# Trains of unread bf16 matmuls in four stages of a one-core decoder kernel

## The diff under test

A helper `keep_warm` issues `count` matmuls of 128x512 in bf16 into a bank whose contents are not in use. It is called ahead of the wait of each weighing but the first in the sigmoid attention (2 matmuls each, 14 per chunk), in the bitnet stage ahead of the wait of the third and fourth hidden block (3 each, 6 per chunk), ten times at planned times between the projections and the output projection of the rwkv stage (3 each, 30 per chunk), and in the fp4 stage ahead of the waits of each of its four gate blocks and of its four transposes back (3 each, 24 per chunk). That is 74 matmuls per chunk and 296 in all.

```diff
--- before.py
+++ after.py
@@ -348,6 +348,13 @@
         at += n
     assert at <= room.shape[1], at
     return out
+
+
+def keep_warm(nc, P, bank, count):
+
+
+    for _ in range(count):
+        nc.tensor.matmul(bank, P.ident_bf[:], P.causal8[:], start=True, stop=True)
 
 
 class Norm(Stage):
@@ -750,6 +757,8 @@
 
         def weigh(n):
             t, a = n // 2, n % 2
+            if n:
+                keep_warm(nc, P, ps[:, V], 2)
             pe.wait_ge(S["expd"], self.at("expd", n + 1))
             if n == 0:
                 pe.wait_ge(S["v_out_dve"], self.at("v_out_dve", 1))
@@ -1163,6 +1172,7 @@
                 pe.wait_ge(S["turned_out"], self.at("turned_out", 1))
                 pe.wait_ge(P.ready["bitnet"], 2)
             if j >= 2:
+                keep_warm(nc, P, ps[:, 3], 3)
                 pe.wait_ge(S["conved"], self.at("conved", j - 1))
             nc.tensor.matmul(ps[:, 1 + j % 2], P.w1q[:, 128 * j:128 * j + 128], xq_t, start=True, stop=True)\
                 .then_inc(S["hid"], 1)
@@ -1307,6 +1317,11 @@
             nc.tensor.matmul(ps[:, j], P.r_w[:, j, 0], feat, start=True, stop=False)
             nc.tensor.matmul(seq3(ps[:, j])[:, :, 1:64], P.r_w[:, j, 1], seq3(feat)[:, :, 0:63], start=False, stop=True)\
                 .then_inc(S["proj"], 1)
+        for k in range(10):
+            yield self.start + 2.6 + 2.0 * k
+            if k == 0:
+                pe.wait_ge(S["x_out"], self.at("x_out", 0))
+            keep_warm(nc, P, ps[:, 3], 3)
         yield self.start + 23.0
         pe.wait_ge(S["mixed"], self.at("mixed", 1))
         pe.wait_ge(S["x_out"], self.at("x_out", 0))
```

## The computation

```
x = _layernorm(x + part(x, ctx))
# layer 0: rotary attention, quaternion Fourier attention, 8 small experts
# layer 1: gated scan, masked cross-attention, bitnet feed-forward (8-bit quantised, conv, silu)
# layer 2: rwkv mixer, sigmoid cross-attention, fp4 feed-forward (block-quantised, gated silu)
# layer 3: attention, relu cross-attention, 16 routed experts of width 512
```

## Baseline

| what | before |
|---|---|
| time, median of 3 runs | 1593.25 us (1589.05 to 1601.78) |
| time of the profiled execution | 1611.03 us |
| its span in the profile | 1609.2 us |
| mean granted TensorE clock | 0.773 |
| PE (matmul) busy | 1205.4 us, 75% |
| DVE (VectorE) busy | 829.1 us, 52% |
| ACT (ScalarE) busy | 643.2 us, 40% |
| from 0 to 1160 us: PE, DVE busy | 869.83 us, 665.31 us |

### One profiled run, no edit

How to read it: one execution, slowest core, us unless ns; L and a number is a source line. 1 busy time by engine, 2 the same in 40 slices (tenths; PEclk the granted TensorE clock), 3 DMA queues, 4 the chain that set the end, 5 groups by cost and what they waited for, 6 DMA issues and landing times. The chain is left out here.

```text
span 1609.2 us, 26075 instructions
## 1 busy us (share of the span) xinstructions
PE 1205.4 (75%) x9501; PEld 879.6 (55%) x9501; DVE 829.1 (52%) x2415; ACT 643.2 (40%) x1189; POOL 231.3 (14%) x394
## 2 busy tenths in 40 slices
PE   5879697755777988876887576778896977868692
PEld 2536454433454555554554244545576867857692
DVE  5762657683546545445467745464533352433423
ACT  3232146244332534312354362144432645535372
POOL 1000000000000010100000000000001343524443
PEclk7586689666768979857697676589955988979797
DMA  9991000000000000000000000000001626345372
GB/s 351 378 391 42 1 1 1 1 1 1 1 1 1 2 8 1 8 0 1 0 1 1 0 1 1 0 1 2 1 8 47 193 71 192 107 147 149 92 221 71
DMA packets 67436, 100.49 MB, mean 62 GB/s; under 512 B 8747, under 2 KB 30763, under 8 KB 66926
## 3 DMA queue, kind: packets, MB, share of 16 engines
q1 hardware_dynamic: 59662, 87.96, 17.1%
q0 software_dynamic: 4480, 9.30, 1.7%
q10 hardware_dynamic: 3168, 1.57, 0.3%
HBM read 54.38 MB, written 44.41 MB: 61 GB/s over the span
## 5 line engine op out<-in xcount | busy, mean ns | idle before, releaser
L384 POOL TENSOR_SCALAR var<-moments 128x4 f32<-128x4 f32 x44 | 11.3, 257 | 1094.1 <-DVE moments L372 1094.1
L594 DVE TENSOR_REDUCE arena<-ps 128x8 f32<-128x512 f32 x128 | 87.6, 684 | 117.2 <-PE ps L492 114.1
L1901 PE MATMUL ps<-e_w,e_h_t 128*128 128x144 f32 (+1 forms) x992 | 144.0, 290 | 0.0
L665 ACT ACTIVATE arena<-arena 128x512 f32<-128x512 f32 x128 | 80.6, 631 | 157.5 <-DVE arena L597 154.4
L1885 PE MATMUL ps<-e_x_t,e_w 128*128 128x128 f32 x992 | 138.4, 285 | 0.0
L2141 DVE COPY e_x_t<-ps 128x128 f32<-128x128 f32 x124 | 36.0, 291 | 185.0 <-PE ps L1877 179.9
L1901 PEld LDWEIGHTS ps<-e_w,e_h_t 128*128 128x128 f32 x992 | 129.4, 194 | 0.1
L1885 PEld LDWEIGHTS ps<-e_x_t,e_w 128*128 128x128 f32 x992 | 128.9, 202 | 0.5 <-DVE e_x_t L2141 0.4
L524 PE MATMUL ps<-v_pairs,arena 128*64 128x18 f32 x2048 | 92.5, 227 | 28.2 <-DVE arena L608 22.9
L1959 ACT ACTIVATE e_h_t<-ps 128x512 f32<-128x512 f32 x124 | 74.0, 597 | 98.8 <-PE ps L1885 96.8
L524 PEld LDWEIGHTS ps<-v_pairs,arena 128*64 128x64 f32 x2048 | 80.7, 156 | 53.5 <-issue 49.0
(11 more groups left out here) (433 smaller groups left out, 2329.3 us busy)
## 6 DMA issues: line engine op xcount, KB each, us to landing
rows<-zero SPq DMA_DIRECT2D x128, 260.0 KB, 8.0
e_w<-in_w SPq DMA_DIRECT2D x124, 256.0 KB
e_x<-rows SPq DMA_DIRECT2D x124, 65.0 KB
w_exp<-in_w SPq DMA_DIRECT2D x1, 4096.0 KB, 19.6
rows<-e_y,e_place POOLq DMA_INDIRECT x93
w_exp<-in_cols SPq DMA_DIRECT2D x1, 1328.0 KB, 13.2
w_exp<-in_cols SPq DMA_DIRECT2D x1, 1152.0 KB, 8.6
xt_all<-in_xt SPq DMA_DIRECT2D x4, 256.0 KB
```

The source lines that it names most:

```text
L594: own.after(nc.vector.tensor_reduce(mx[:, n % 2], sc, AX.X, ALU.max))
L665: nc.scalar.activation(prob[:, n % 2], prob[:, n % 2], ACT.Exp, scale=scale).then_inc(S["expd"], 1)
L1901: mm = nc.tensor.matmul(ps[:, Y + s % 2, first:NE + D], self.h_t[:, s % 3, 128 * j:128 * j + 128], self.w2[:, s % 4, j, first:], start=(j ...
```

## Forecast, written ahead of the run

VectorE was taken as the bound where rwkv and bitnet overlap, TensorE at clock 0.50 where sigmoid attention and fp4 follow. Gains of 5.7 and 1.8 us made 7.5 per pass, 15 in two: 1593 - 15 = 1578 us, range 1545 to 1615.

## Timing with the edit

Run time went up by 0.69%.

| | before | after |
|---|---|---|
| median time, 42 runs each | 1601.18 us | 1608.86 us |
| ratio, after to before | | 1.0069, 95% interval 1.0048 to 1.0091 |
| span of the profiled execution | 1609.2 us | 1608.4 us |
| mean granted TensorE clock of it | 0.773 | 0.811 |
| PE busy | 1205.4 us | 1246.5 us |

The kernel became slower by 0.7%, that is 0.0069 x 1601 = 11.0 us. The ratio leaves out the seven longest of the 42 runs of the kernel before as disturbed (and the ratios of the first four experiments eleven of 35), so it is larger than the quotient of the two medians; over all runs the means are 1609.2 and 1600.4 us, 8.8 us apart.

What follows compares the result with a forecast made beforehand.

Steps and rivals of the forecast that it cites:

- VectorE is the bound where rwkv and bitnet overlap, so trains there win little: Rwkv beside bitnet: VectorE busy 9.55 of 10 us, TensorE 3.43, clock 0.50; trains fill idle time, winning little directly.
- A train matmul costs 0.24 us at the high clock and 0.44 at the low one: All 296 added matmuls: estimated 0.24 us each at the high clock, 0.44 at the low, 71 to 130 us in all.
- Most of the added matmuls fall into waits; on the path are 36 a pass, 8.6 us: Most train time falls into waits; on the path 26 matmuls (6.2 us) from 430 to 460 us, ten (2.4) from 380 to 390.
- The trains raise the clock, and that saves 11.9 and 4.2 us a pass: TensorE-bound sigmoid attention and fp4: 26.5 us of work shrinks by 11.9 (430 to 460 us), 9.28 by 4.2 (380 to 390).
- From 430 to 460 us 5.7 us a pass stay: Sigmoid attention and fp4, 430 to 460 us: 11.9 us saved, less 6.2 for 26 train matmuls, leaves 5.7 us gained.
- From 380 to 390 us 1.8 us a pass stay: TensorE-bound window from 380 to 390 us: 4.2 us saved, less 2.4 for ten train matmuls, leaves 1.8 us gained.
- The way to a slower kernel, that the clock stays at 0.50: TensorE-bound stretches: clock stays 0.50, 36 matmuls cost 0.44 us each, 32 us in all, giving 1625 us; no separate chance given.

Runs made afterwards that it cites:

- the first four experiments: Against the kernel before: only S1's trains kept, ratio 1.0064; only S2's, 0.9975; only S3's, 1.0064; all 296 matmuls 16 columns wide instead of 512, 1.0063.

## Review

### Why the forecast failed

**The main cause.** The trains' own time on TensorE's busy path is more than what the higher clock gives back. In the three stretches that hold 212 of the 296 matmuls, over both passes, the trains are busy for 65.1 us; 18.1 us of that is idle time they took, the clock saves 36.1 us of other work, and 10.9 us are left as loss. One of the six stretches had a lucky course of the clock in the trace of before; against three other traces the clock saves some 6.6 us more and the loss in the traces is 4.3 us. The trains fill so little idle time because few of them stand in TensorE's order directly ahead of a long wait. With only the trains of the stretch S1 (first stream's sigmoid attention beside the second's rwkv) the kernel took 10.3 us more than before, with only those of S3 (second stream's fp4 beside the first's last self-attention) 10.3 us more, with only those of S2 (first stream's fp4 beside the second's sigmoid attention) about 4 us less; all together 11.0 us more. In S3 the trains leave the four waits of over a microsecond as long as they were in the first pass (1.5, 4.4, 1.3 and 2.4 us). Forty-eight matmuls put ahead of a wait in S1 instead won about 4 us. Not explained are more than half of the 10.3 us with S3's trains alone, of which the trace shows 3 to 4, and a part of the 10 us that 296 matmuls of only 16 columns at the same places cost.

How that looks is best seen in S1. The PE timeline of the kernel before (start, duration, work, idle time before it):

```profile
380.72 1.98 PE L744 MATMUL ps<-arena 32*64 32x256 f32 x16 [4.03 <-ACT arena L818]
382.63 2.39 PE L762 MATMUL ps<-v_pairs,arena 128*64 128x16 f32 x32
384.96 1.98 PE L744 MATMUL ps<-arena 32*64 32x256 f32 x16
386.87 3.72 PE L762 MATMUL ps<-v_pairs,arena 128*64 128x16 f32 x48
```

The same work in the kernel after:

```profile
373.86 1.98 PE L751 MATMUL ps<-arena 32*64 32x256 f32 x16 [4.63 <-ACT arena L827]
375.78 1.03 PE L357 MATMUL ps<-causal,ident_bf 128*128 128x512 bf16 x2
376.74 1.49 PE L771 MATMUL ps<-v_pairs,arena 128*64 128x16 f32 x16
378.16 2.31 PE L357 MATMUL ps<-causal,ident_bf 128*128 128x512 bf16 x5
380.41 1.49 PE L771 MATMUL ps<-v_pairs,arena 128*64 128x16 f32 x16
381.83 1.98 PE L751 MATMUL ps<-arena 32*64 32x256 f32 x16
383.74 2.31 PE L357 MATMUL ps<-causal,ident_bf 128*128 128x512 bf16 x5
385.99 1.30 PE L771 MATMUL ps<-v_pairs,arena 128*64 128x16 f32 x16
387.22 0.61 PE L357 MATMUL ps<-causal,ident_bf 128*128 128x512 bf16 x2
387.75 0.90 PE L771 MATMUL ps<-v_pairs,arena 128*64 128x16 f32 x16
```

The wait for ScalarE is still there, 4.63 us long, and no train is in it: all stand behind the score block that waits. When it ends, the clock is at the low level (1.2 GHz: the scores take 1.98 us), and the trains of both streams, five matmuls at a time, each push the weighing behind them back by some 2.25 us. Nearly every step of the chain now has a train behind it. The clock comes up only at about 387 us, when nearly all is paid. The idle time that the trains did take in S1 is mostly that of two other waits: one of 3.01 us ahead of a weighing, which had five train matmuls directly ahead of it, shrank to 0.33, and the one of 6.39 us at the end of the stretch, with nine ahead of it, to 4.45. The Trainium skill (TensorE: Matmul & The Clock Gate, Architectural detail) says that TensorE's queue reorders only in part, by pulling weight loads ahead of matmuls in flight. The trace agrees: no train's matmul passed the blocked scores in those 4.63 us.

With eight matmuls ahead of that wait, and no other trains, the PE timeline is this (the trace has a record of seven of each eight):

```profile
367.34 1.49 PE L773 MATMUL ps<-v_pairs,arena 128*64 128x16 f32 x16 [3.60 <-ACT arena L829]
369.16 3.10 PE L357 MATMUL ps<-causal,ident_bf 128*128 128x512 bf16 x7 [0.33 <-issue]
372.87 1.09 PE L753 MATMUL ps<-arena 32*64 32x256 f32 x16 [0.61 <-ACT arena L829]
373.89 1.65 PE L773 MATMUL ps<-v_pairs,arena 128*64 128x16 f32 x32
375.70 1.67 PE L357 MATMUL ps<-causal,ident_bf 128*128 128x512 bf16 x7 [0.16 <-issue]
377.30 1.09 PE L753 MATMUL ps<-arena 32*64 32x256 f32 x16
378.33 2.54 PE L773 MATMUL ps<-v_pairs,arena 128*64 128x16 f32 x48
```

The idle time of 4.03 us shrank to 0.61, the scores behind it take 1.09 us and not 1.98, and three weighings take 2.54 us and not 3.72. The second train there is on the path (1.67 us with no wait around it), and still the stretch won 2.3 us in each pass.

Point by point:

- *VectorE is the bound where rwkv and bitnet overlap, so trains there win little.* Not contradicted. That stretch changed by +0.4 and -0.3 us in the two passes though the clock rose from 0.50 to 0.79 over the same 10 us of VectorE's work. But without any trains it took 95.0 to 101.3 us in the traces of the other kernels, and its 84 train matmuls were not run alone, so a gain or loss of a few us there would not show.
- *A train matmul costs 0.24 us at the high clock and 0.44 at the low one.* Right: a train of five pushes its follower back by 2.25 us at the low level (0.45 each), and one from 388.58 to 389.77 us by 1.19 us (0.24 each).
- *Most of the added matmuls fall into waits; on the path are 36 a pass, 8.6 us.* This is the step that failed, a term of the sum that was far too small. The three stretches hold 106 train matmuls a pass, and over both passes 65.1 - 18.1 = 47 us of them stood on the path, where the forecast had 2 x 8.6 = 17 us. The forecast took idle time of an engine as room for work without asking where in the engine's order that work stands.
- *The trains raise the clock, and that saves 11.9 and 4.2 us a pass.* Right in its size: 32.2 us were forecast for both passes, and 31.9 us measured in the two stretches that hold those windows (first stream's sigmoid attention beside the second's rwkv, and its fp4 beside the second's sigmoid attention). That the sums come so close is luck, as single terms were off by up to 1.5 us and a forecast window is only a part of its stretch. The mean clock went from 0.773 to 0.811. The Trainium skill (TensorE: Matmul & The Clock Gate, Part 1) has the throttled state as the default, which activity releases. The trace of after agrees, with 0.56 from 430 to 440 us, when TensorE was busy for all of the 10 us, and 0.92 in the 10 us behind it. The trace of before shows the other side: TensorE was busy for 10.00 of 10 us from 440 to 450 us there, without trains, and the clock stayed at 0.50 to 460 us.
- *From 430 to 460 us 5.7 us a pass stay.* The sign was right. The stretch that holds it (the first stream's fp4 beside the second's sigmoid attention) shrank by 1.4 and 3.6 us. The clock saved 10.8 and 12.9 us where 11.9 were forecast; the trains cost 9.4 and 9.2 us, net of idle time, where 6.2 were.
- *From 380 to 390 us 1.8 us a pass stay.* The sign was wrong. That stretch (the first stream's sigmoid attention beside the second's rwkv) grew by 6.2 and 1.6 us. The forecast had ten sigmoid train matmuls at the high clock; the second stream's rwkv trains landed among them, three more in a group, and in the first pass they ran at the low level.
- *Left out of the sum:* the second stream's fp4 trains. They run beside the first stream's last self-attention, which has trains of its own and a mean clock of 0.93 from 500 to 520 us before. In the first pass there was little clock to win and no room, and the trains cost 2.6 to 4.0 us there; in the second they won back what they cost, laid against the three other traces. Timed alone they cost 10.3 us, and 15.4 us when doubled.
- *The way to a slower kernel, that the clock stays at 0.50.* That is not what happened. The kernel got slower with a higher clock.

### What to carry to other kernels

A train of idle matmuls fills a wait only if it stands ahead of it in the engine's order; look at what the engine is blocked on, and count every train behind that as work on the path. Where two instruction streams share one engine, look at what the other stream has in those places, and leave the trains out wherever VectorE or ScalarE is the bound or the clock is high already. A higher mean clock is no proof of a gain: the length of a stretch is, if it comes back alike in several traces.

### What was not expected of the hardware

- 296 matmuls of 16 columns instead of 512, at the same places, left the mean clock at 0.775 and still made the kernel 0.6% slower (1.0023 to 1.0102). Five of them in a row delayed the next matmul by 0.24 us. That explains a part; the rest is open. The mean clock over all its runs was a little lower (0.772) than over those of the kernel before (0.777).
- The first stream's last self-attention in the second pass, without trains of the second stream's fp4 beside it, took 65.7 us in one trace and 72.3 in three others, with the granted clock at 1.00 or at 0.58 from 36 to 56 us into it. So in a single stretch one trace can be off by more than half of the effect of such a change. What came back alike in both passes or in several kernels (44.9 us for the first stream's sigmoid stretch in all eight cases without trains there) could be trusted.
